# A transformer layer with ternary feed-forward weights on eight cores: attention projected head by head instead of in pairs of heads, with two reorderings in the layer norms behind it

### Which function is being tuned?

```python
x = x + layernorm(attn(layernorm(x), Wq, Wk, Wv, Wo))
x = x + layernorm(ffn(layernorm(x), W_up, W_gate, W_down))
# x: (4, 2048, 2048) f32, 16 heads of 128, W_up/W_gate: (8192, 2048), W_down: (2048, 8192)

def attn(x, Wq, Wk, Wv, Wo):
    q, k, v = heads(x @ Wq), heads(x @ Wk), heads(x @ Wv)
    scores = einsum('bthd,bshd->bhts', q, k) * tril(ones((T, T)))   # masked scores are 0, not -inf
    a = softmax(scores / T ** 0.5)
    return einsum('bhts,bshd->bthd', a, v).reshape(B, T, H * Dh) @ Wo

def ternary_quant(w):
    scale = mean(abs(w)) + 1e-8
    return clip(round(w / scale), -1, 1) * scale

def ffn(x, W_up, W_gate, W_down):
    hidden = silu(x @ ternary_quant(W_up).T) * (x @ ternary_quant(W_gate).T)
    return hidden @ ternary_quant(W_down).T
```

### What does the change do?

Everything is done by single heads (NG = 1). The first stage projects V, K and Q of heads 0 and 1 alone, V of each tile of x right after its transposes, and K and Q between the transposes of the tiles to come; V is copied out of PSUM by ScalarE there. Q of heads 2 to 15 moves into attention: per head 40 pieces (8 of Q, 16 of V, 16 of K, four matmuls of 512 columns or sixteen of 128 each) are spread evenly over the first 356 of the 384 steps, two heads ahead. V is projected with 128 columns for each matmul instead of 256, twice as many matmuls, and copied four tiles at a time. x has six buffers instead of five, the normalised tile four instead of eight; K and V have three buffers. Half of the first output weights is loaded before the absolute sums are all done, and the second half of the output weights after the last K. In the second layer norm ScalarE computes 1/std of the next tile ahead of normalising the current one. At the end, scaling (ScalarE) and sums (VectorE) of a tile follow its own statistics, and the next tile's statistics come ahead of the current tile's last sum.

```diff
-    def __init__(self, T=2048, D=2048, E=8192, B=4, NG=2, SUPER=8):
+    def __init__(self, T=2048, D=2048, E=8192, B=4, NG=1, SUPER=8):
...
+    NE = H * NH
+    NP = 40
+    LE = NE - NH - 4
+    vw = 129
...
     xt = [arena_x[:, i * D:(i + 1) * D] for i in range(2)]
-    wqk = [at(arena_x_h, f"wqk{i}", (128, hD), BF16, delta=(8 + i) * D) for i in range(4)]
+    wk = [at(arena_x_h, f"wk{i}", (128, D), BF16, delta=8 * D + 2 * i * D) for i in (0, 1)]
     xn2 = [at(arena_x_h, f"xn2_{i}", (128, D), BF16, delta=8 * D + 2 * i * D) for i in (0, 1)]
-    x1t = [at(arena_d_h, f"x1t{i}", (128, D), F32, delta=4 * i * D) for i in range(3)] + xt
+    x1t = [at(arena_bc_h, f"x1t{i}", (128, D), F32, delta=4 * (i + 1) * D) for i in range(3)] + \
+          [at(arena_d_h, "x1t3", (128, D), F32, delta=2 * kw + 2 * vb)] + xt
+    NX = len(x1t)
     abt = xt + abx
...
+    def piece(pc):
+
+        h, r = divmod(pc, NP)
+        for kind, first in (("k", 24), ("v", 8), ("q", 0)):
+            if r >= first:
+                return h + 2, kind, (r - first) // 4, (r - first) % 4
+
+    def pieces(e):
+
+        n = NP * (H - 2)
+        return range(e * n // LE, (e + 1) * n // LE) if e < LE else range(0)
+
+    def suffix_first(pc):
+
+        h, kind, b, qtr = piece(pc)
+        return (kind, b, qtr) == ("k", 1, 0)
+
+    def turn(e):
+
+        return e // NH - 1 if e % NH == 4 and e >= NH else None
 
...
+    U0 = len(unit)
+    for e_ in range(NE):
+        if turn(e_) is not None:
+            unit["t", turn(e_)] = len(unit)
+        for pc_ in pieces(e_):
+            if suffix_first(pc_):
+                unit["u", piece(pc_)[0]] = len(unit)
+            if piece(pc_)[3] == 3:
+                h_, kind_, b_, _ = piece(pc_)
+                unit[kind_, h_, b_] = len(unit)
     unit["t", H - 1] = len(unit)
...
+        return bank[n % 4] if n < U0 else bank[6 + n % 2]
...
+    def abs_s(e):
+        return [a for a in range(4, NAB) if (a - 4) * (LE - 4) // (NAB - 4) + 1 == e]
...
             for i in range(NAB):
                 wi, ec, _ = abs_of(i)
                 if i < 2:
-                    sy.wait_ge(l1_xn, 14 + i)
-                elif i < 4:
-                    sy.wait_ge(l1_tr, 2 * TT)
-                else:
+
+                    sy.wait_ge(l1_xn, 11 + i)
+                elif i >= 4:
                     sy.wait_ge(ab_f[i % 4], i // 4)
...
             g.wait_ge(l1_mv, 1)
-            ld_w(WqL[0], 0)
-            ld_w(WqL[1], 1)
+            for h in (0, 1):
+                g.dma_start(out=wv[h], in_=WvR[h]).then_inc(wv_in[h], 16)
             g.wait_ge(l1_mv, 3)
-            ld_w(WqL[2], 2)
-            ld_w(WqL[3], 3)
+            for h in (0, 1):
+                g.dma_start(out=wk[h], in_=WkL[h]).then_inc(wk_in[h], 16)
+            g.wait_ge(l1_mv, 6)
+            for h in (0, 1):
+                g.dma_start(out=wq[h], in_=WqL[h]).then_inc(wq_in[h], 16)
             g.dma_start(out=masks_b[:, :], in_=masks_in[:, :]).then_inc(c_in, 16)
             g.dma_start(out=G_b, in_=G_in[:, :]).then_inc(c_in, 16)
             g.dma_start(out=U_b[:, :], in_=U_in[:, :]).then_inc(c_in, 16)
...
+            for h in range(2, H):
+
+                g.wait_ge(pj, unit["q", h - 2, 1] + 1)
+                g.dma_start(out=wq[h % 2], in_=WqL[h]).then_inc(wq_in[h % 2], 16)
+                g.wait_ge(pj, unit["v", h - 2, 3] + 1)
+                g.dma_start(out=wv[h % 2], in_=WvR[h]).then_inc(wv_in[h % 2], 16)
+                g.wait_ge(pj, unit["k", h - 2, 3] + 1)
+                g.dma_start(out=wk[h % 2], in_=WkL[h]).then_inc(wk_in[h % 2], 16)
+
...
+            g.wait_ge(l1_tr, 2 * TT)
+            ld_wo(0, 0)
+            ld_wo(0, 1)
             for i in range(4):
                 g.wait_ge(ab_f[i], NAB // 4)
-            for half in (0, 1):
-                for q in range(4):
-                    w = DC * hD // 4
-                    g.dma_start(out=(wo1, wo2)[half][:, q * w:(q + 1) * w],
-                                in_=WoR[half][:, q * w:(q + 1) * w]).then_inc(wo_in[4 * half + q], 16)
+            ld_wo(0, 2)
+            ld_wo(0, 3)
+            g.wait_ge(pj, unit["k", H - 1, 3] + 1)
+            for q in range(4):
+                ld_wo(1, q)
...
-            def copy_v(gi, st):
-                n = unit["v", gi, st]
...
+            def copy_v(h, b):
+                n = unit["v", h, b]
                 v.wait_ge(pj, n + 1)
...
+                v.tensor_copy(Vb[h % 3][:, 4 * b * vw:4 * (b + 1) * vw].rearrange("p (c n) -> p c n", n=vw)[:, :, 0:128],
+                              bank_of(n).rearrange("p (c n) -> p c n", n=128)).then_inc(ev, 1)
...
+            st1(0)
+            nm1(0)
+            st1(1)
+            for i in range(4):
+                nm1(i + 1)
+                ev1(i)
+                st1(i + 2)
+            for b in (0, 1):
+                for j in range(4):
+                    nm1(4 * b + j + 5)
+                    if j < 2:
+                        copy_k(j, b)
+                    else:
+                        copy_q(j - 2, b)
+                    ev1(4 * b + j + 4)
+                    st1(4 * b + j + 6)
+            nm1(13)
+            st1(14)
+            nm1(14)
+            copy_k(0, 2)
+            ev1(12)
+            ev1(13)
+            st1(15)
+            nm1(15)
+            copy_k(1, 2)
+            ev1(14)
+            ev1(15)
+
+            v.wait_ge(l1_xn, TT)
+            for i in range(3):
+                v.memset(Vb[i].rearrange("p (c n) -> p c n", n=vw)[:, :, 128:129], 1.0).then_inc(v1s, 1)
+            absum((0, 2))
+            for h in (0, 1):
+                copy_k(h, 3)
+            for h in (0, 1):
+                copy_u(h)
...
+            for e in range(NE):
+                if e + 2 < NE:
+                    mask(e + 2)
+                if turn(e) is not None:
+                    copy_t(turn(e))
+                for pc in pieces(e):
+                    h, kind, b, qtr = piece(pc)
+                    if suffix_first(pc):
+                        copy_u(h)
+                    if qtr == 3 and kind == "q":
+                        copy_q(h, b)
+                    elif qtr == 3 and kind == "v":
+                        copy_v(h, b)
+                    elif qtr == 3:
+                        copy_k(h, b)
+                h, i = divmod(e, NH)
+                c, _, _, masked = p.steps[i]
+                if masked and c in (3, 9, 15):
+                    norm(h, {3: 2, 9: 1, 15: 0}[c])
+                absum(abs_s(e))
...
             v.wait_ge(a_nm, QT)
             st_f(0)
-            value_f(0)
             for qk in range(QT):
-                if qk + 1 < QT:
-                    st_f(qk + 1)
-                    value_f(qk + 1)
+                value_f(qk)
                 da = down_out[:, qk * 1536:(qk + 1) * 1536]
                 v.wait_ge(f_va, qk + 1)
                 v.wait_ge(f_x[qk], 32)
...
                 v.wait_ge(f_xn, 2 * qk + 2)
                 v.scalar_tensor_tensor(x1f[qk][:, hD:1536], da[:, hD:1536], lnn[2][:, qk:qk + 1], x1f[qk][:, hD:1536],
                                        ALU.subtract, ALU.add)
+                if qk + 1 < QT:
+                    st_f(qk + 1)
                 v.scalar_tensor_tensor(x1f[qk][:, 1536:D], bankD[qk], lnn[2][:, qk:qk + 1], x1f[qk][:, 1536:D],
                                        ALU.subtract, ALU.add).then_inc(f_ad, 1)
...
+            rs1(0)
+            xn(0)
+            rs1(1)
+            for i in range(4):
+                xn(i + 1)
+                ev1(i)
+                rs1(i + 2)
+            xn(5)
+            rs1(6)
+            for b in (0, 1):
+                for h in (0, 1):
+                    copy_v(h, b)
+                for j in range(4):
+                    xn(4 * b + j + 6)
+                    ev1(4 * b + j + 4)
+                    rs1(4 * b + j + 7)
+            for h in (0, 1):
+                copy_v(h, 2)
+            xn(14)
+            ev1(12)
+            rs1(15)
+            xn(15)
+            for i in (13, 14, 15):
+                ev1(i)
+            absum((1,))
+            for h in (0, 1):
+                copy_v(h, 3)
+            absum((3,))
...
-            for qk in range(QT):
-                rs(qk, a_mv, a_ln, a_rs, 0, epsb[:, 0:1])
-                if qk >= 2:
-                    copy_h2(qk - 2)
-                rs(qk, b_mv, b_ln, b_rs, 1, epsb[:, 0:1])
+            def norm2(qk):
                 s.wait_ge(b_nm, qk + 1)
                 s.wait_ge(b_rs, qk + 1)
                 if qk >= 2:
                     s.wait_ge(b_tr, 2 * (qk - 1))
                 s.activation(xn2[qk % 2], x2[qk % 4], AF.Identity, bias=lnn[1][:, qk:qk + 1],
                              scale=lnr[1][:, qk:qk + 1]).then_inc(b_xn, 1)
+
+            for qk in range(QT):
+                rs(qk, a_mv, a_ln, a_rs, 0, epsb[:, 0:1])
+                if qk >= 1:
+                    norm2(qk - 1)
+                if qk >= 2:
+                    copy_h2(qk - 2)
```

(221 more changed lines are left out.)

163 lines of the change are left out of this document (39 added, 124 removed).

### What did one profiled run look like?

How to read it: one execution, slowest core, us unless ns; L and a number is a source line. 1 busy time by engine, 2 the same in 40 slices (tenths; PEclk the granted TensorE clock), 3 DMA queues, 4 the chain that set the end, 5 groups by cost and what they waited for, 6 DMA issues and landing times.

```text
span 2327.5 us, 35262 instructions; the slowest of 8 cores (2319.9 to 2327.5 us)
## 1 busy us (share of the span) xinstructions
PE 2208.9 (95%) x12568; PEld 1157.4 (50%) x12568; DVE 1050.6 (45%) x1564; ACT 1301.6 (56%) x1516; POOL 171.6 (7%) x328
## 2 busy tenths in 40 slices
PE   2999999999999889799999999999999999999996
PEld 1446667756765644344444444444444444444442
DVE  4544555555555435644445444454444222332335
ACT  3332444444444532476776677666776665666683
POOL 1110000000000000000000000000000000000020
PEclk9999999999999999899999999999999999999998
DMA  9789778877886582677777777676775444545586
GB/s 237 155 166 288 220 246 246 238 218 236 254 228 226 152 192 91 217 231 240 237 231 253 235 237 242 230 257 229 236 246 156 149 142 130 172 140 166 150 241 243
DMA packets 109739, 488.97 MB, mean 210 GB/s; under 512 B 12232, under 2 KB 12248, under 8 KB 83968
## 3 DMA queue, kind: packets, MB, share of 16 engines
q1 hardware_dynamic: 63360, 331.38, 43.9%
q0 software_dynamic: 46208, 155.34, 25.3%
HBM read 503.45 MB, written 16.78 MB: 224 GB/s over the span
## 4 chain that ended last, share of the span: by engine, by line
PE 88%; DVE 4%; ACT 3%; issue 2%; DMA 2%; DVEq 0%; ACTq 0%; SPq 0%; POOL 0%; POOLq 0%
PE R L1307 38%; PE R L1317 18%; PE R L1096 14%; PE R L1131 9%; PE R L1186 3%; PE R L1223 3%; PE R L1172 3%; DMA x1t<-xs 2%; ACT strip L975 1%; DVE bst L812 1%; DVE stats L576 1%; DVE x L806 0%; DVE x L808 0%; PE R L1141 0%; PE R L1193 0%
## 5 line engine op out<-in xcount | busy, mean ns | idle before, releaser
L1307 PE MATMUL R<-h_T,tt 128*128 128x512 bf16 x4032 | 870.7, 379 | 1.4 <-DVE tt L768 1.4
L1307 PEld LDWEIGHTS R<-h_T,tt 128*128 128x128 bf16 x4032 | 394.3, 98 | 476.6 <-issue 1.6
L975 ACT ACTIVATE strip<-R 128x512 bf16<-128x512 f32 (+3 forms) x384 | 178.2, 490 | 320.0 <-DVE R L665 254.7
L1096 PE MATMUL R<-arena_a,wqk 128*128 128x512 bf16 x1280 | 298.7, 382 | 14.2 <-ACT arena_a L949 14.2
L1131 PE MATMUL R<-wvg,arena_a 128*128 128x256 bf16 x2048 | 242.0, 273 | 0.0
L995 ACT ACTIVATE tt<-fs,s_up 128x1024 bf16<-128x1024 f32 x126 | 143.8, 1141 | 139.1 <-PE R L1307 139.1
L1131 PEld LDWEIGHTS R<-wvg,arena_a 128*128 128x128 bf16 x2048 | 199.1, 98 | 27.7 <-issue 0.2
L1096 PEld LDWEIGHTS R<-arena_a,wqk 128*128 128x128 bf16 x1280 | 124.7, 98 | 146.6 <-issue 18.3
L768 DVE TENSOR_TENSOR tt<-tt,G_b 128x1024 bf16<-128x1024 bf16 x126 | 87.2, 692 | 175.2 <-ACT G_b L998 175.2
L1186 PE MATMUL R<-Vb,strip 128*128 128x129 bf16 x1152 | 126.1, 222 | 30.8 <-ACT strip L975 30.5
L768 DVE TENSOR_TENSOR tt<-tt,strip 128x1024 bf16<-128x1024 bf16 x126 | 87.2, 692 | 143.1 <-ACT strip L998 143.1
(11 more groups left out here) (205 smaller groups left out, 2476.8 us busy)
## 6 DMA issues: line engine op xcount, KB each, us to landing
arena_x<-DownR SPq DMA_DIRECT2D x64, 1024.0 KB, 8.8
fs<-UpL SPq DMA_DIRECT2D x126, 512.0 KB, 5.2
fs<-GateL POOLq DMA_DIRECT2D x126, 512.0 KB, 7.1
arena_x<-UpL SPq DMA_DIRECT2D x32, 1024.0 KB, 8.2
arena_x<-GateL SPq DMA_DIRECT2D x32, 1024.0 KB, 7.1
abx<-UpL SPq DMA_DIRECT2D x32, 1024.0 KB, 6.4
abx<-GateL SPq DMA_DIRECT2D x32, 1024.0 KB, 8.8
fs<-DownR SPq DMA_DIRECT2D x64, 512.0 KB, 4.0
```

The source lines that it names most:

```text
L975: s.activation(pst[e % 4][:, 0:nt * 128], bank[e % 3][:, 0:nt * 128], AF.Exp).then_inc(sx, 1)
L1096: ins = t.matmul(bank_of(n), wsl[:, (dc % 8) * 128:(dc % 8 + 1) * 128], h_Tv[:, dc, tb * 512:(tb + 1) * 512], start=(dc == 0), stop=(dc == ...
L1307: ins = t.matmul(reg[:, t0:t1], w_t[:, dc * 128:(dc + 1) * 128], h2_Tv[:, dc, t0:t1], start=(dc == 0 and t0 % 512 == 0), stop=(dc == DC - ...
```

### How fast was the old version?

| what | before |
| --- | --- |
| median of 3 runs | 2331.12 us (2329.49 to 2615.36) |
| the profiled execution, its time | 2329.0 us |
| its span on the slowest core, core 3 | 2327.5 us |
| TensorE (PE) busy | 2208.9 us, 95% |
| VectorE (DVE) busy | 1050.6 us, 45% |
| ScalarE (ACT) busy | 1301.6 us, 56% |
| TensorE idle, span less busy | 118.6 us |
| DMA, first of 40 slices (58 us) | 9 tenths busy, 237 GB/s |
| V projection (line 1131) | 2048 matmuls of 256 columns, 242.0 us; its weight loads 98 ns mean of one |
| K and Q projections (line 1096) | 298.7 us in 1280 matmuls of 512 columns and 56.6 us in 256 more |

### Faster or slower?

New time over old: 0.9948, so faster.

The changed kernel takes 2318.89 us (median of 5 runs), the kernel before 2331.36 us in the same comparison: a ratio of 0.9948, 95% interval 0.9929 to 0.9968. That is about 12 us or 0.5% faster; 36 us were forecast. The profiled execution took 2318.67 us, its slowest core (core 7) has a span of 2317.1 us.

The account below looks back on a forecast made before the run. TensorE was taken to bound the kernel, busy 2208.9 of 2327.5 us. Terms 15 + 16 + 3 + 4 + 4 - 6 = 36 us gave 2295 us, range 2270 to 2322; within 2% had 0.64.

Parts of the forecast that it names:

- from which 28 us were forecast: Projections and attention: gains of 15 us (first stage), 16 us (attention), 3 us (output weights), less 6 us for V projection.
- terms that were priced at 8 of the 36 us: Second layer norm, 4 us of 7.1 us waiting for residual sums; kernel end, about 4 us by overlapping statistics and sums.
- the step that failed: First stage: ends near 115 us with TensorE 28 us idle instead of 43; 15 us gained.
- transfer plus a tail: First stage: about 87 us of work beside about 97 us of transfer (23 MB), plus first tile and tail, near 115 us.
- The rate of V: V projection: 2048 matmuls at 109 ns (223 us) become 4096 at 56 ns (229 us), 6 us more.
- The slower kernel that was feared: V projection: every matmul waits 98 ns for weights, 401 us instead of 223, kernel near 2467 us; slower by over 2% 0.06.
- one term that was nothing: Attention stage's extra term: 3 us gained for output weights that are there sooner.
- the 16 us that were counted: Attention: of 30.5 us in which values wait for exponentials, 16 us gained, as only 28 steps lack projections.
- The second layer norm: Second layer norm: of 7.1 us waiting for the residual sums, 4 us gained.
- The end: Kernel end: 8 us from last statistics to last sum, with tile 6's sums between; overlapped, about 4 us go.

### Why was the prediction wrong in size?

The direction was right, the size was not: 36 us were forecast, 12 us came. The main cause of the 12 us is the new order in the layer norms and at the end: the kernel before with only these lines took 2319.36 us, a ratio of 0.9946 to the kernel before, and the whole change took 2318.89 us, a ratio of 0.9948. The rewrite of projections and attention, from which 28 us were forecast, is worth nothing: the output projection starts at 828.6 us on average over the cores before and at 828.9 us after. The right direction is therefore in good part luck: the gain came from terms that were priced at 8 of the 36 us.

On the slowest cores of the two profiles the span fell by 10.4 us: 14.9 us less idle time in attention (16 and 3 us were forecast), 2.0 us more of it in the first stage (15 us less were forecast), 10.3 us more work in both (6 us), 0.3 us more in the first half of the output projection, 9.7 us less in the second half with the second layer norm (4 us), 3.9 us less at the end (4 us), and 5.5 us more in the down projection, which no term had.

**The first stage: the step that failed.** The prediction took 87 us of TensorE work to lie beside 97 us of transfers, and let the stage end near 115 us with 28 us idle instead of 43 us. The first scores start at 146 us: 46.2 us idle and 99.8 us of work, so that 18 of the 31 us missed are idle time and 13 us work. The transfers were taken too long, if anything: 16 tiles of x in two pieces and six head weights, 38 transfers of 512 KB, are 19.9 MB, not the 23 MB that were counted, and 20.1 MB were moved in the first 85 us. Transfers do not set the end of the stage: windows of the changed kernel, core 7 (length, busy time of PE, PEld, DVE, ACT, POOL, granted clock, DMA share, GB/s):

```profile
0.00:36.00 36.00, 7.67 (x68) 6.99 (x69) 12.56 (x32) 11.39 (x14) 3.03 (x9) 1.00 0.93 217
36.00:85.00 49.00, 39.25 (x394) 28.45 (x393) 24.59 (x50) 24.46 (x29) 2.65 (x5) 0.93 0.93 251
85.00:150.00 65.00, 56.89 (x559) 39.93 (x558) 34.57 (x62) 32.15 (x40) 3.17 (x6) 0.95 0.55 146
```

TensorE gets 7.7 us of work done in the first 36 us, and behind 85 us, with transfers at about half share, it is busy 57 of the next 65 us. Work that cannot begin because its first operands are late is not hidden beside a transfer, it is pushed behind it. The sum of "transfer plus a tail" held only if TensorE had kept pace with the tiles from the start.

**Why TensorE did not keep pace.** ScalarE copied a tile's transposes only after it had normalised a tile further on, and TensorE's V products stood in order behind that copy. ScalarE in the changed kernel (start us, length us):

```profile
76.02 2.09 ACT L934 ACTIVATE xn<-x1t,nmr,rstd 128x2048 bf16<-128x2048 f32 x1 [0.66 <-DVE nmr L584]
78.02 1.00 ACT L939 ACTIVATE arena_a<-R 128x1024 bf16<-128x1024 bf16 x1
```

The copy at 78.02 us starts the moment normalising lets go, and TensorE has been idle for 3.32 us when it goes on at 79.17 us. The Trainium skill, "TensorE: Matmul & The Clock Gate", section "Architectural detail: the array is 16× 32×32, not 1× 128×128", states that ScalarE's queue is strictly first in, first out; this trace agrees. With the copies put ahead of normalising, a swap of two lines in each of two loops, the first scores start at 136.6 us on average and the kernel takes 2307.50 us instead of 2318.89 us. With the V weights asked for at the start as well it takes 2303.05 us, and the first scores start at 130.6 us, after 145.3 us on average with the change alone. So 15 of the 31 us by which the first stage missed its forecast end are shown to come from ScalarE's order and the late request for the V weights; the 16 us to 115 us that are left were not tried. Part of them is the next point, and part a wait of 6.0 us for VectorE, which copies its half of the first tile behind the statistics of the next. The kernel before has the same order of normalising and copying, with 14.2 us of waits for copies; whether it would gain from the swap too was not tried.

**TensorE's work grew by 10 us, not 6.** The rate of V was forecast right: 55.9 ns from one matmul of 128 columns to the next, where 56 ns were taken from the transposes, so 229 us for all 4096. The slower kernel that was feared, in which each V matmul waits for its weight load of 98 ns, did not come: the loads are overlapped. The Trainium skill, "TensorE: Matmul & The Clock Gate", section "Back-to-back issue gap", gives some 81 ns for a sustained stream of weight loads and matmuls of 128 columns; the measured 55.9 ns differ, and decide. What came on top is the clock. In the first stage the granted clock is 0.95 on average, and four slices of 15 us that hold a gap of 2.6 to 3.3 us (45 to 60, 75 to 90 and 105 to 135 us) show 0.89. Full speed is 2.4 GHz, and the other level 1.2 GHz: behind the gap of 3.32 us 32 V matmuls took 3.19 us, where 32 took 1.95 us at full clock, and the sixteen K matmuls after them 4.06 us instead of 3.62 us. So a gap costs more than its own length. The kernel before pays this too, though its column reads 1.00 in the first stage. First sixteen K matmuls of the kernel before, behind a gap, and sixteen at full clock, then those of the changed kernel:

```profile
48.55 6.33 PE L1096 MATMUL R<-arena_a,wqk 128*128 128x512 bf16 x16 [12.61 <-ACT arena_a L949]
...
55.61 3.62 PE L1096 MATMUL R<-arena_a,wqk 128*128 128x512 bf16 x16
```

```profile
82.15 4.06 PE L1124 MATMUL R<-arena_a,wk 128*128 128x512 bf16 x16
```

Summed over the first stage, what such rows took beyond rows of the same count at full clock is some 6 us before and some 11 us after, an estimate from the timelines of the two slowest cores. The 5 us between the two and the 6 us of V come near the 10.3 us measured, and the 11 us after are most of the 13 us by which the stage's work exceeded the 87 us of the forecast. No run isolated it.

**Attention: near the forecast, with one term that was nothing.** Values wait 4.9 us for exponentials instead of 30.5 us, more than the 16 us that were counted; new waits for VectorE's copies of V and K (3.7 and 3.0 us) took a part back, and idle time in attention fell by 14.9 us. The 3 us for output weights that are there sooner had nothing to stand on: no wait for them is among those of the kernel before, and the first half of the output projection takes 59.4 us after 59.1 us. Q, V and K of later heads do fill the steps that had none. But moving Q there saved nothing by itself, since in the first stage before, from about 70 us on, TensorE had been busy almost without a gap (0.7 us of waits up to the first scores) while it projected Q and then K and V. Most of the 14.9 us were eaten by the 10.3 us of added busy time and by 2.0 us more idle time in the first stage.

**The second layer norm: 4 us forecast, 9 us measured.** Only the direct waits of TensorE for the residual sums (7.1 us) were counted, and of them a part. But the chain through VectorE and ScalarE sets the pace of a tile here: with 1/std of the next tile ahead of normalising, a tile takes 8.5 us instead of 9.6 us, and with eight tiles in a row the stage shrinks from 101.0 to 91.8 us on average. With this order alone in the kernel before, 92.2 us were measured for the stage and 2321.33 us for the kernel. On the slowest cores 6 us of this are idle time of TensorE (18.4 to 12.4 us), though its waits for normalised tiles grew from 6.4 to 9.6 us, and 3.7 us are busy time of the same 480 matmuls (83.1 to 79.4 us), with the granted clock at 0.96 instead of 0.93.

**The end: right.** The time from the last matmul to the end of the span fell from 21.7 to 17.8 us, 3.9 us for the 4 us that were forecast. The stretch that was named, from the last tile's statistics to its last sum, gave 2.3 us of it (8.0 to 5.7 us); another 1.3 us came because these statistics start 0.1 us instead of 1.4 us behind the last matmul. In kernel time, putting this order on top of that of the second layer norm moved 2321.33 us to 2319.36 us, which is not clear of noise. Ahead of the end, the slowest core of the changed kernel lost 5.5 us in the last quarter of the down projection, with one wait of 3.9 us for a tile of weights; the other seven cores show at most 2 us there. The kernel before with only the layer-norm orders also lost 5.4 us there on its slowest core, with a wait of 3.5 us, so it does not need the new attention; its cause stays open.

### What carries over to other kernels?

Ahead of counting a stage as the longer of its transfers and its work, check when the work can start and what each in-order program makes it wait for: here idle time left attention and came back as added work and as idle time in the first stage. In the program of an engine that serves others, put the short operation that someone waits for (a copy, 1/std) ahead of the long one that nobody needs yet; twice here moving a few lines was worth 9 to 11 us, where the restructured attention as it was ordered was worth nothing. A row of waits names only the last one: the pace of a whole tile, start of a sum to start of the next, shows what a chain costs.

### What did the runs show of the hardware that was not expected?

Matmuls of 128 columns, each with its own weight load, keep 55.9 ns from one to the next over runs of 64, so two of them cost 112 ns against 109 ns for one of 256 columns: halving the width cost 3%. The granted clock of the profile read 1.00 over 45 to 60 us of the kernel before, where sixteen matmuls of 512 columns took 6.33 us instead of 3.62 us: the rows show a slow clock that the column does not. Asking for weights earlier mostly moved the wait, from 11.5 us for the weights to 22.0 instead of 14.4 us for copies, and gained 3.1 us, as long as the order of the engine in between stayed the same.
